# Collecting the experts' answers and the attention's projections in one block, with new engines for two of the sums

**Trace summary.** One profiled execution on the slowest core, in us unless ns is written; L12 is line 12 of the kernel. 1 busy time (PEld: TensorE's weight loads), 2 busy tenths in 40 slices (PEclk: granted clock), 3 DMA queues, 4 the chain that ended last, 5 costly groups with the idle time before them and its releaser, 6 DMA issues. The chain is left out here.

```text
span 1115.8 us, 22179 instructions
## 1 busy us (share of the span) xinstructions
PE 836.7 (75%) x6741; PEld 651.3 (58%) x6741; DVE 813.0 (73%) x2500; ACT 401.8 (36%) x766; POOL 458.5 (41%) x507
## 2 busy tenths in 40 slices
PE   5876756279999706589999999697666643999990
PEld 3444436269999604356666667363444443999990
DVE  7699999445556668778888888477999981555564
ACT  3634332212222103425555555473343220222220
POOL 2000768624545562413433333300048673555451
PEclk8888877679999956869999999897978866999996
DMA  9799011023323142622221111000001101323226
GB/s 198 112 245 228 31 35 52 20 68 94 98 64 96 31 147 66 188 59 60 59 58 58 58 58 31 3 0 1 1 18 37 50 16 53 89 83 81 65 71 226
DMA packets 116880, 83.93 MB, mean 75 GB/s; under 512 B 18286, under 2 KB 106070, under 8 KB 115280
## 3 DMA queue, kind: packets, MB, share of 16 engines
q1 hardware_dynamic: 104736, 66.35, 23.9%
q0 software_dynamic: 9216, 12.40, 3.5%
q10 hardware_dynamic: 2864, 4.40, 1.1%
HBM read 42.74 MB, written 46.73 MB: 80 GB/s over the span
## 5 line engine op out<-in xcount | busy, mean ns | idle before, releaser
L762 POOL DMA_INDIRECT queue<-Z,put_at x128 | 168.2, 1314 | 264.4 <-issue 140.2
L1016 POOL DMA_INDIRECT answers<-prodQ,answer_at x160 | 155.8, 974 | 167.8 <-DVE prodQ L989 122.0
L948 ACT ACTIVATE prodQ<-pair 128x1024 f32<-128x1024 f32 x80 | 81.9, 1024 | 253.0 <-PE pair L910 253.0
L910 PE MATMUL pair<-prodQ 128*128 128x256 f32 x640 | 155.2, 386 | 2.8 <-DVE prodQ L957 2.8
L1201 DVE TENSOR_REDUCE kT<-bank 128x3 f32<-128x384 f32 x256 | 135.0, 553 | 30.4 <-PE bank L1193 24.0
L920 PE MATMUL bank<-prodQ 128*128 128x128 f32 x1280 | 155.7, 275 | 0.0
L920 PEld LDWEIGHTS bank<-prodQ 128*128 128x128 f32 x1280 | 149.2, 192 | 0.1
L1435 POOL TENSOR_SCALAR_AFFINE_SELECT prodV<-prodV 128x512 f32<-128x512 f32 x128 | 81.8, 639 | 142.0 <-ACT prodV L1560 141.7
L957 DVE TENSOR_SCALAR prodQ<-bank,lnp 128x256 f32<-128x256 f32 x80 | 43.5, 544 | 129.3 <-PE bank L899 129.3
L910 PEld LDWEIGHTS pair<-prodQ 128*128 128x128 f32 x640 | 117.6, 194 | 17.2 <-DVE prodQ L957 2.1
L1560 ACT ACTIVATE prodV<-pair 128x768 f32<-128x768 f32 x128 | 103.4, 810 | 57.1 <-PE pair L1462 56.8
(11 more groups left out here) (211 smaller groups left out, 1698.3 us busy)
## 6 DMA issues: line engine op xcount, KB each, us to landing
queue<-blank SPq DMA_DIRECT2D x2, 5280.0 KB, 36.8
prodQ<-queue SPq DMA_DIRECT2D x80, 132.0 KB, 2.5
answers<-blank SPq DMA_DIRECT2D x2, 4096.0 KB, 29.8
prodQ<-in_L_ffn_moe_w_dram SPq DMA_DIRECT2D x32, 256.0 KB, 3.1
prodQ<-q_parts SPq DMA_DIRECT2D x33, 128.0 KB
V<-answers SPq DMA_DIRECT2D x16, 256.0 KB, 6.6
kT<-answers ACTq DMA_DIRECT2D x16, 256.0 KB, 7.6
q_parts<-kT SPq DMA_DIRECT2D x16, 192.0 KB, 2.4
```

Source lines behind the costliest of these rows:

```text
L762: pool.indirect_dma_start(queue, bass.IndirectOffsetOnAxis(ap=put_at[:, j, k:k + 1], axis=0), Z2[:, j, :], None, bounds_check=E * CAP - 1, ...
L910: ins = pe.matmul(st_ps[b][:, :, :].rearrange("p a c -> p (a c)")[:, f * CH:(f + 1) * CH], w1s[u][:, f * P:(f + 1) * P], xeT[b], start=Tru ...
L948: act.activation(hidden[q % 2].rearrange("p a b -> p (a b)"), st_ps[q % 2][:, :, :].rearrange("p a c -> p (a c)"), ACT.Gelu).then_inc(h_re ...
L1016: pool.indirect_dma_start(answers, bass.IndirectOffsetOnAxis(ap=answer_at[q % NCH][:, a:a + 1], axis=0), ye[q % 2][:, a * D:(a + 1) * D], ...
```

**Starting point.**

| | before |
|---|---|
| median of 3 runs | 1119.45 us (1117.61 to 1120.67) |
| the profiled execution | 1118.5 us |
| its span | 1115.8 us |
| PE busy | 836.7 us (75%) |
| DVE busy | 813.0 us (73%) |
| ACT busy | 401.8 us (36%) |
| POOL busy | 458.5 us (41%) |

**Computes.**

```python
x = x + 0.5 * ffn(norm(x))      # attention over axis 0 (16 long), then 8 experts, 2 for each token
x = x + attn(norm(x))           # attn(y) = attention(norm(y)) @ wo + y; 16 heads of width 8, causal
x = x + 0.5 * ffn(norm(x))

# inside ffn: h is the sum after its own attention, experts are chosen by softmax and top 2,
# each holds at most cap tokens
moe = zeros.at[padded_ids].add(exp_out * padded_probs[:, None])
return h + moe
```

**Modification.**

1. In the first half, collecting and the long attention's projections become one stage at the end of the experts' block (class `Projections`). The barrier with the clearing of semaphores between them goes, and loops are unrolled with plain counts. The second half collects as before.
2. GpSimd adds the two answers of a group of four tiles; VectorE adds that sum to `X` and takes the statistics. The second answers lie in `prodV` and no longer in `kT`; `rest` lies in `sc`.
3. The norm's factors are worked out for the first 8 tiles once two groups are in, and for the other 24 at the end. ScalarE computes the update of `X`, which was VectorE's.
4. The clears of the attention's operands are spread: two of 128x4096 on ScalarE, one on VectorE as before, the others on GpSimd between its low parts.
5. In the kernel's setup the first factors are computed for 16 tiles at once, and `normalise(n + 2)` comes ahead of later statistics.

```diff
                     if half == 0:
                         chain(statistics_of(0))
-                    factors_of(0, 8)
+                        chain(statistics_of(1))
+                    factors_of(0, 8 if half else 16)
                     normalise(0, 0)
                     normalise(1, 1)
-                    if half == 0:
-                        chain(statistics_of(1))
-                    factors_of(8, NT if half else 16)
+                    if half:
+                        factors_of(8, NT)
                     for n in range(G):
+                        if n + 2 < G:
+                            normalise(n + 2, n % 2)
                         if half == 0 and n < 2:
                             ins = statistics_of(n + 2)
                         if half == 0 and n == 1:
                             chain(ins)
                             factors_of(16, NT)
-                        if n + 2 < G:
-                            normalise(n + 2, n % 2)
                         keep_k(n, n % 2)
...
-                        act.wait_ge(coef, 1 if n < 2 else 2 if half or n < 4 else 3)
+                        act.wait_ge(coef, 1 if n < (2 if half else 4) else 2)
...
-                    if not last:
-                        dve.wait_ge(mixed, g + 1)
-                        for j in range(a, b):
-                            ins = dve.bn_stats(stats[:, j, :], X[:, j, :])
                 dve.wait_ge(mixed, NT // PIECE)
-
-            def collect_gpsimd(pool):
-                if not last:
-                    for m in stack_space[0:2]:
-                        pool.memset(m, 0.0).then_inc(cleared, 1)
-                    for v in Vp:
-                        pool.memset(v, 0.0).then_inc(cleared, 1)
-                    pool.wait_ge(cleared, 6)
-                    for k_ in ks:
-                        pool.memset(k_[MROW:MROW + 3, :, :], 1.0).then_inc(cleared, 1)
-                    pool.wait_ge(cleared, 9)
-                    for v in Vp:
-                        pool.memset(v[:, :, :, HD:HD + 1], 1.0).then_inc(cleared, 1)
-                    pool.wait_ge(cleared, 12)
...
-        rest = [[m[:, 4 * w:4 * w + 4, :].rearrange(flat) for m in prodV] for w in range(2)]
+        rest = [[sc[2 * w + i][:, :, :, :].rearrange("p a s h -> p (a s h)") for i in range(2)] for w in range(2)]
...
+                def vector(self, dve):
+                    chain = Chain(dve, ln_own)
+
+                    def add(g):
+                        a, b = 4 * g, 4 * g + 4
+                        dve.wait_ge(paired, g + 1)
+                        dve.tensor_tensor(X[:, a:b, :], X[:, a:b, :], first_rows[g], ALU.add).then_inc(added, 1)
+                        dve.wait_ge(added, g + 1)
+                        for j in range(a, b):
+                            ins = dve.bn_stats(stats[:, j, :], X[:, j, :])
+                        return ins
...
                         ins.then_inc(z_ready, 1)
-                        for k in range(4):
-                            j = n * 4 + k
-                            dve.tensor_scalar(X[:, bass.ds(j, 1), :], X[:, bass.ds(j, 1), :],
-                                              grow[:, bass.ds(j, 1)], shift[:, bass.ds(j, 1)],
-                                              ALU.mult, ALU.add)
...
+                    dve.memset(stack_space[2], 0.0).then_inc(cleared, 1)
+                    add(0)
+                    chain(add(1))
+                    factors_of(0, 8)
+                    normalise(0)
+                    normalise(1)
+                    for g in range(2, G):
+                        ins = add(g)
+                    chain(ins)
+                    factors_of(8, NT)
+                    for n in range(G):
+                        if n + 2 < G:
+                            normalise(n + 2)
+                        leave_rest(n)
...
+                def gpsimd(self, pool):
+                    def low_parts(n):
+                        u = n % 2
+                        pool.wait_ge(mid_ready, n + 1)
+                        for w in range(2):
+                            ins = pool.tensor_tensor(parts[w][u][:, SLOT[w][2], :], rest[w][u],
+                                                     parts[w][u][:, SLOT[w][1], :], ALU.subtract)
+                        ins.then_inc(lo_ready, 1)
+
+                    for g in range(G):
+                        pool.wait_ge(got[g], 32)
+                        pool.tensor_tensor(first_rows[g], first_rows[g], second_rows[g], ALU.add).then_inc(paired, 1)
+                    pool.wait_ge(cleared, 3)
+                    low_parts(0)
+                    for n in range(1, G):
+                        pool.wait_ge(lo_ready, n)
+                        if n < 4:
+                            pool.memset(ks[n - 1][MROW:MROW + 3, :, :], 1.0).then_inc(cleared, 1)
+                            pool.wait_ge(cleared, 3 + n)
+                        elif n < 7:
+                            pool.memset(Vp[n - 4], 0.0).then_inc(cleared, 1)
+                            pool.wait_ge(cleared, 2 * n - 1)
+                            pool.memset(Vp[n - 4][:, :, :, HD:HD + 1], 1.0).then_inc(cleared, 1)
+                            pool.wait_ge(cleared, 2 * n)
+                        low_parts(n)
...
+                    def high_parts(n):
+                        u = n % 2
+                        act.wait_ge(qk_ps, n + 1)
+                        if n >= 2:
+                            act.wait_ge(parts_out[u], 64 * (n // 2))
+                        for w in range(2):
+                            ins = act.activation(parts[w][u][:, SLOT[w][0], :], pqk[u][:, w, :], ACT.Copy)
+                        ins.then_inc(hi_ready, 1)
+
+                    def mid_parts(n):
+                        u = n % 2
+                        act.wait_ge(rest_ready, n + 1)
+                        for w in range(2):
+                            ins = act.activation(parts[w][u][:, SLOT[w][1], :], rest[w][u], ACT.Copy)
+                        ins.then_inc(mid_ready, 1)
+
+                    def update(n):
+                        act.wait_ge(z_ready, n + 1)
+                        act.wait_ge(coef, 1 if n < 2 else 2)
+                        for j in range(4 * n, 4 * n + 4):
+                            act.activation(X[:, j, :], X[:, j, :], ACT.Identity, bias=shift[:, j:j + 1],
+                                           scale=grow[:, j:j + 1])
+
+                    def clear_stack(i):
+                        act.activation(stack_space[i].rearrange(flat).rearrange("p (n f) -> p n f", f=D),
+                                       bcast(blank[:, 0:D], 1, NT), ACT.Copy).then_inc(cleared, 1)
...
+                    scale(0)
+                    scale(1)
+                    for n in range(2):
+                        high_parts(n)
+                        mid_parts(n)
+                        update(n)
+                    scale(2)
+                    for n in range(2, G):
+                        if n + 1 < G:
+                            scale(n + 1)
+                        high_parts(n)
+                        mid_parts(n)
+                    for n in range(2, G):
+                        update(n)
+
+            ffn_half(0, False, Projections())
...
-        ffn_half(0, stages == 1)
-        if stages >= 2:
-            recycle_semaphores()
-            attention_half()
-        if stages >= 3:
-            recycle_semaphores()
-            ffn_half(1, True)
+        attention_half()
+        recycle_semaphores()
+        ffn_half(1, True)
```

More of the change, by code:

```diff
@@ L369, in macaron_kernel, with ffn_half @@
         ye = [prodQ[1][:, 14 + i, :] for i in range(2)]
-        def ffn_half(half, last):
+        def ffn_half(half, last, projections=None):
             L = f"f{half}"
@@ L452, in _ @@
                             factors_of(16, NT)
-                        if n + 2 < G:
-                            normalise(n + 2, n % 2)
                         keep_k(n, n % 2)
                     dve.tensor_tensor(rho[:, :], variances[:, 1, :], r01[:, :], ALU.mult).then_inc(coef, 1)
-                    dve.wait_ge(coef, 4 - half)
+                    dve.wait_ge(coef, 3)
                     dve.tensor_tensor(rho[:, :], rho[:, :], r0[:, :], ALU.mult).then_inc(coef, 1)
-                    dve.wait_ge(coef, 5 - half)
+                    dve.wait_ge(coef, 4)
                     dve.wait_ge(v_copied, done(G - 1))
@@ L1072, in collect_scalar @@
                        .then_inc(got[j // PIECE], 16)
[L1073 to L1079, removed]
             def collect_sync(sp):
@@ L1085, in collect_sync @@
                       .then_inc(got[j // PIECE], 16)
[L1086 to L1091, removed]
+                for g in range(NT // PIECE):
+                    sp.wait_ge(mixed, g + 1)
+                    sp.dma_start(outv[:, g * PIECE:(g + 1) * PIECE, :], X[:, g * PIECE:(g + 1) * PIECE, :])\
+                      .then_inc(stored, 16)
+                sp.wait_ge(stored, 16 * (NT // PIECE))
```

(113 more changed lines are left out.)

86 lines of the change are left out of this document (37 added, 49 removed).

**Outcome.** About level: a run takes 0.47% less time than it did.

| | before | after |
|---|---|---|
| median | 1120.19 us (1117.61 to 1122.14, 5 runs) | 1114.55 us (1113.61 to 1114.83, 5 runs) |
| ratio | | 0.9953, interval 0.9939 to 0.9968 |
| span of the profiled execution | 1115.8 us | 1111.9 us |
| DVE / ACT / POOL busy | 813.0 / 401.8 / 458.5 us | 803.6 / 421.1 / 461.8 us |

The kernel became 5.6 us faster, where 10.5 were forecast. The median lies inside the stated range; the gain is about half of what was forecast.

The account below looks back on a forecast made before the run. The prediction saw no full engine but a chain of small steps, then groups paced at 6 us by the loop over two buffers. 1119.45 less 9 (head start) and 1.5 (setup) gives 1109 us, range 1101 to 1116.5.

Parts of the forecast that it names:

- this idle time: At the boundary between two blocks: every engine stands idle from 411 to 417 us.
- the head start of the first group: GpSimd's low parts of group 0: start near 422.5 instead of 433.3 us; 9 us gained after taking off 2.
- 2 us for GpSimd and VectorE getting in each other's way: Allowance taken off the earlier start of group 0's low parts, leaving 9 us gained.
- the early round of factors: On VectorE after the first two groups: sixteen steps of about 0.22 us, or 3.6 us.
- the six later groups: VectorE's sums and statistics for the other six groups, after the first normalisations: 10.9 us.
- eight normalisations: On VectorE after the first factors: eight normalisations of 0.344 us each, 2.8 us.
- the pace of the groups: After the low parts of group 0: each group of four tiles stays at about 6 us.
- no engine is full: Where the change acts: the stage is a chain of small steps; from 459 to 465 us VectorE works 3.12 us.
- the loop of splitting, sending and freeing the two buffers: In the projections: this loop sets the 6 us per group, so moving X's updates to ScalarE buys little.
- 1.5 us from the setup: In the setup: one round of factors goes, 3.6 us of VectorE at most, counted as 1.5 us gained.
- just fit into 6 us: On GpSimd: clears of 3.5 us each between low parts of 2.4 us just fit into a group's 6 us.
- The prediction's worst case: Clears do not fit, six groups 2 to 3 us longer; sums and late updates eat the head start: about 1124 us.

**Why the prediction was right and wrong.**

**The main cause of the gain is the boundary that went.** Before, no engine worked from 411 to 417 us, and VectorE stood idle for 6.86 us between the last statistics of the experts' block and the norm's factors, at the barrier that goes with the clearing of semaphores. With the factors worked out once for all tiles the kernel took 1111.4 us, and with the barrier and the clearing of semaphores put back into it 1116.1 us; the stage itself (from the start of VectorE's clear of 128x4096, ahead of the answers' arrival, to its last step on the row maxima) was 4.2 us longer. The whole change made that stage 4.9 us shorter. The boundary was not put back into the kernel of the change itself, which works the factors out in two rounds. The prediction named this idle time and left it out of the new chain, and it was right there.

**Right in size, partly by luck: the head start of the first group.** The forecast was that GpSimd's low parts of group 0 would start 9 us earlier, at 422.5 us plus 2 us for GpSimd and VectorE getting in each other's way. They started at 424.20 in place of 433.28 us, 9.1 earlier. The 2 us were too few: the early round of factors, counted as sixteen steps and 3.6 us, has twenty steps and took 8.6 us. Other terms were too long and made up for it: the six later groups took 9.1 us and not 10.9 (four statistics in a row take 0.87 us, less than four times their length of 0.28, since they overlap), eight normalisations 2.1 and not 2.8, and the first sum started at 393.4 and not at 394. That these errors cancelled was luck.

**Wrong: that the pace of the groups would stay as it was.** The prediction took about 6 us for a group of four tiles from the kernel before and held it fixed. From the low parts of group 0 to those of group 7 it took 39.0 us before and 42.7 us after, 5.6 and 6.1 us for a group. The prediction did not look at the order in which ScalarE executes its part. In the changed kernel ScalarE does the updates of `X` for groups 0 and 1 and the high and mid parts of group 1 ahead of scaling group 2. The transposed tiles of group 2 lay ready at 422.8 us and were scaled at 430.50; from group 1 to group 2 it took 8.75 us in place of 5.74, and the head start fell from 9.1 to 5.4 us. With that one scaling moved to right behind the mid parts of group 0 the seven steps took 39.0 us again, the stage ended 3.7 us earlier, and the kernel took 1111.1 us in place of 1114.55. So an engine that is 38% busy over the kernel held the chain through its order, not through its load. This is the step that failed, and at 3.7 us it is most of the missing 4.9.

**Wrong reading beneath it: "no engine is full".** The prediction read the pace off the stretch from 459 to 465 us, where VectorE works 3.12 us, and concluded that the loop of splitting, sending and freeing the two buffers sets it. The stretches just ahead, in the kernel before (busy us of TensorE, of its weight loads, of VectorE, ScalarE and GpSimd; then granted clock, DMA share, GB/s):

```profile
435.00:441.00 6.00, 2.82 (x15) 2.13 (x14) 6.00 (x11) 2.90 (x5) 2.85 (x3) 0.85 0.47 131
441.00:447.00 6.00, 6.00 (x20) 3.69 (x19) 6.00 (x13) 2.90 (x5) 2.47 (x3) 0.58 0.67 175
447.00:453.00 6.00, 3.71 (x18) 2.27 (x17) 6.00 (x13) 2.90 (x5) 2.32 (x2) 0.99 0.62 175
453.00:459.00 6.00, 5.20 (x18) 3.34 (x17) 6.00 (x13) 2.90 (x5) 2.33 (x2) 0.73 0.60 175
```

VectorE works without a pause from 435 to 459 us, at 5.74 us for a group, and the updates of `X` are part of that work. So there it was full, and the change did take work off it. That the pace gained nothing by it even so is what the runs show: with the scaling of group 2 moved ahead seven steps took 39.0 us, as in the kernel before. In that kernel ScalarE waited 0.6 to 1.9 us ahead of each of the last five groups for the DMA that frees a buffer, and GpSimd worked without a pause over the first three; other limits of nearly the same length took VectorE's place. The updates alone were not put back on VectorE.

**Wrong in size: 1.5 us from the setup.** The prediction counted 1.5 us for a round of factors that the setup no longer does. The first product of the short attention, VectorE's first step after the setup's block, starts at 47.2 us in both traces. The round of factors that was taken out was not on the path.

**Right, though it was not the limit in the kernel after: GpSimd's clears "just fit into 6 us".** With two of the three 3.5 us clears moved into GpSimd's idle time the kernel took 1114.7 us, no less than the 1114.55 of the change. With the scaling moved ahead, GpSimd's low parts and clears follow each other without a gap, 5.92 us for a group: they fit, and then they set the pace of the first groups.

**The prediction's worst case had the wrong carrier.** It feared that clears, sums and late updates would eat the head start. A part of it was eaten, but by the late scaling. ScalarE's late updates cost nothing there: the 24 of them run from 466.67 to 475.99 us, and VectorE's maxima end the stage at 477.0. The two early updates were part of what stood ahead of the scaling; how much they alone cost, and how much the high and mid parts of group 1, was not separated.

**What the other parts are worth.** Beside the early round of factors, GpSimd's sums of row pairs bring nothing: with both sums back on VectorE the kernel took 1114.0 us, and the stage was 1.9 us shorter. They take 0.69 us for each group off VectorE, and stretch its small steps beside them to 1.2 us. The early factors for 8 tiles bring nothing either: with one round for all 32 tiles the low parts of group 0 start 1.8 us earlier. It is the two together that do not pay. With one round of factors, VectorE's last statistics end 23.9 us after its clear starts, against 26.0 in the kernel before, where it adds both answers itself; so without the early round the sums on GpSimd may be worth about 2 us, which was not tested alone. The forecast counted both as parts of the head start. The Trainium skill, "SBUF — State Buffer", section "SBUF: two separate sides", says that VectorE and GpSimd take turns on a shared pair of ports, as an exclusive lock held for the whole instruction, where VectorE runs in a two-port mode or has two inputs in SBUF (the latter only against a GpSimd instruction that reads SBUF). The traces agree: small steps of 0.2 us take 1.18 to 1.24 beside pair sums of 1.33, four normalisations take 4.08 us in place of 1.11 where the end of a clear and then two low parts run beside them (they end at 432.47, the low parts at 432.39), and VectorE's sums of two SBUF tensors keep their 0.69 us beside GpSimd's clears before the change.

**Left open.** The kernel with the boundary put back is still 3.3 us faster than the kernel before (its stage 2.2 us shorter). It keeps the sums on GpSimd, the updates on ScalarE and the spread clears, and these were not undone one by one there. By its trace the low parts of group 0 start 4.9 us earlier than before, counted from VectorE's clear: 2.0 us because the statistics end earlier, 1.9 because the idle time at the barrier is 4.95 us against 6.86, and 1.1 between the factors and the low parts. The scaling of group 2 comes late in it too, and 2.2 us are left at the end of the stage. Why the idle time was shorter was not tested. Behind the stage the traces of these kernels differ by up to 2.8 us (632.8 to 635.6 us), so a difference of a microsecond between two medians says nothing about the stage by itself.

**What to carry to other kernels.**

When work is moved to an engine with room, write down the order in which that engine will execute it, and ask for each step what stands in line ahead of it: a step that another engine waits for goes first, updates that nobody waits for go last. Before putting elementwise work on GpSimd beside VectorE, look at what VectorE does at that moment: short dependent steps suffer most, since each may wait for a whole GpSimd instruction. Read a loop's pace in each of its stretches, not in its last one alone. And a boundary between blocks with a barrier and cleared semaphores is a term of its own, to be read from the idle stretch that all engines share.

**What the runs showed of the hardware that was not expected.**

A step of VectorE on 8 columns, 0.17 us alone, takes up to 1.24 us beside GpSimd's sums of 1.33 us, while a step between two of those goes through in 0.16 us. VectorE's large sums can be caught as well: with the factors worked out once, the third sum took 1.73 us and the fourth 0.85, against 0.69 alone.

```profile
397.65 1.73 DVE L1246 TENSOR_TENSOR X<-X,V 128x512 f32<-128x512 f32 x1 [0.25 <-POOL V L1308]
...
400.20 0.85 DVE L1246 TENSOR_TENSOR X<-X,V 128x512 f32<-128x512 f32 x1
```
